# Reading one more chunk back in the third pass of a graph kernel, with the weights on ScalarE and the sums in two column tiles

**Profile.** How to read it: one execution, slowest core, us unless ns; L and a number is a source line. 1 busy time by engine, 2 the same in 40 slices (tenths; PEclk the granted TensorE clock), 3 DMA queues, 4 the chain that set the end, 5 groups by cost and what they waited for, 6 DMA issues and landing times. The chain is left out here.

```text
span 8663.8 us, 218504 instructions
## 1 busy us (share of the span) xinstructions
PE 6230.9 (72%) x64450; PEld 5437.6 (63%) x64450; DVE 5273.5 (61%) x25185; ACT 2559.4 (30%) x6005; POOL 6268.3 (72%) x6512
## 2 busy tenths in 40 slices
PE   4888888888888666666666666666666667777776
PEld 3777777777777555555555555555555556666665
DVE  8999999999998633333333333333333367777777
ACT  3444444444444422222222222222222211111112
POOL 6766766666666577777777777777777767777775
PEclk8999999999999655555555555555555589999999
DMA  3211211111222644444444444444444456666664
GB/s 112 56 56 56 57 56 56 56 56 56 56 56 52 171 113 112 113 114 112 113 114 112 113 113 112 113 113 112 113 113 112 114 159 178 178 178 178 178 178 140
DMA packets 903947, 942.64 MB, mean 109 GB/s; under 512 B 301996, under 2 KB 744230, under 8 KB 903658
## 3 DMA queue, kind: packets, MB, share of 16 engines
q0 software_dynamic: 261520, 544.21, 22.6%
q1 hardware_dynamic: 353577, 254.51, 10.5%
q10 hardware_dynamic: 288818, 143.56, 5.9%
HBM read 769.12 MB, written 175.69 MB: 109 GB/s over the span
## 5 line engine op out<-in xcount | busy, mean ns | idle before, releaser
L620 POOL DMA_INDIRECT arena<-table,idx x4444 | 4258.7, 958 | 1381.3 <-issue 1353.1
L632 POOL DMA_INDIRECT arena<-in_x_dram,idx x1944 | 1851.0, 952 | 843.2 <-issue 589.5
L1447 DVE TENSOR_TENSOR arena<-psum,arena 128x512 f32<-128x512 f32 x404 | 279.4, 692 | 2256.6 <-DMA arena<-table,idx 2249.6
L842 PE MATMUL psum<-ident,arena 128*40 128x128 f32 x3248 | 760.5, 414 | 1183.1 <-DVE arena L1204 1183.1
L974 ACT ACTIVATE arena<-psum 128x294 bf16<-128x294 f32 x2608 | 1087.3, 417 | 1497.3 <-PE psum L736 1363.8
L779 PE MATMUL psum<-arena,y_all 128*128 128x96 bf16 x15876 | 1450.4, 213 | 0.0
L850 PE MATMUL psum<-arena 40*128 40x64 f32 x6464 | 1402.6, 408 | 0.4
L850 PEld LDWEIGHTS psum<-arena 40*128 40x128 f32 x6464 | 1347.6, 317 | 44.6 <-ACT arena L1041 14.9
L842 PEld LDWEIGHTS psum<-ident,arena 128*40 128x40 f32 x3248 | 435.8, 144 | 1385.0 <-issue 1231.3
L779 PE MATMUL psum<-arena 128*128 128x96 bf16 x7938 | 1299.2, 214 | 0.0
L779 PEld LDWEIGHTS psum<-arena,y_all 128*128 128x128 bf16 x15876 | 1224.1, 103 | 45.2
(11 more groups left out here) (217 smaller groups left out, 8377.6 us busy)
## 6 DMA issues: line engine op xcount, KB each, us to landing
edge_rows<-arena ACTq DMA_DIRECT2D x404, 320.0 KB, 2.9
arena<-edge_rows SPq DMA_DIRECT2D x404, 320.0 KB
arena<-table,idx POOLq DMA_INDIRECT x4444
arena<-src_lo SPq DMA_DIRECT2D x406, 160.0 KB
arena<-in_x_dram,idx POOLq DMA_INDIRECT x1944
arena<-x_pad SPq DMA_DIRECT2D x162, 64.0 KB
x_part<-arena ACTq DMA_DIRECT2D x162, 64.0 KB
table<-arena SPq DMA_DIRECT2D x14, 672.0 KB, 4.9
```

The costliest lines, as they stand in the source:

```text
L620: pool.indirect_dma_start(out=place[:, s, u, :], out_offset=None, in_=table, in_offset=bass.IndirectOffsetOnAxis(idx[:, s, u:u + 1], 0)).t ...
L632: pool.indirect_dma_start(out=rows0[:, k % SLOTS0, u, :], out_offset=None, in_=x, in_offset=bass.IndirectOffsetOnAxis(idx0[:, q:q + 1], 0) ...
L842: last = nc.tensor.transpose(oh_psum(at % 2)[:, u * P:(u + 1) * P], onehot[:, at, u, :], ident[:, :])
```

**Old kernel.**

| what | value |
|---|---|
| median of three runs | 8665.05 us (8660.79 to 8665.48) |
| profiled execution, its own time | 8666.1 us |
| its span | 8663.8 us |
| busy over the span | PE 72%, PEld 63%, DVE 61%, ACT 30%, POOL 72% |
| busy from 7200 to 8500 us (in pass 3), of 1300 us | PE 964.47, PEld 843.30, DVE 937.14, ACT 171.92, POOL 993.12 us |
| granted TensorE clock there | 1.00 of full speed |
| granted TensorE clock from 3100 to 6800 us (pass 2) | 0.52 |
| DMA share, traffic from 7200 to 8500 us | 0.61, 178 GB/s |

**Task.**

```python
x = _layernorm(x + _L0_gnn_ref(x, W1, b1, W2, src, dst))
# second layer
edge_weight = sigmoid(gelu(concat(x[row], x[col]) @ mlp_w1 + mlp_b1) @ mlp_w2 + mlp_b2)[:, 0]
ew_f = concat([edge_weight, ones(n)])
deg = segment_sum(ew_f, col_f)
dinv = where(deg > 0, rsqrt(deg), 0.0)
norm = dinv[row_f] * ew_f * dinv[col_f]
out = segment_sum((x @ conv_w)[row_f] * norm[:, None], col_f) + conv_b
x = _layernorm(x + out)
```

**Patch.** Six chunks of a batch are stored and read back, two are gathered. VectorE makes the one-hot and the weights, and eight ScalarE activations with a per-row scale multiply the one-hot chunk by chunk. The sums of even and odd chunks go to two column tiles of TensorE (output rows 0 to 39 and 64 to 103 of one PSUM bank); ScalarE copies both, and the turning becomes a product with two stacked identities, which adds the two as it turns. The candidates of the look-up take two PSUM banks a turn, and the sums two banks in all. The window is read without a bounds check at run time. (Some semaphores of other passes are merged as well.)

```diff
-KEPT = 5
+KEPT = 6
+TILE = 64
+TILES = 2
 ...
-        sums_sb = scratch[0:WIN, o4:o4 + 2 * C].rearrange("w (b c) -> w b c", b=2)
+        TALL = (TILES - 1) * TILE + WIN
+        sums_sb = scratch[0:TALL, o4:o4 + 2 * C].rearrange("w (b c) -> w b c", b=2)
+        stacked = scratch[:, o5:o5 + WIN]
 ...
         def candidates(q, u):
-            return psum[:, 4 + q, u * NT:(u + 1) * NT]
+            return psum[:, 2 + 2 * q + u // 3, (u % 3) * NT:(u % 3 + 1) * NT]
 ...
# TensorE, weighted_sums and turn_sums
-                pe.wait_ge(s_copied, c * SLOTS + (s + 1))
+                pe.wait_ge(s_copied, c * SLOTS + (s + 3))
                 for u in range(UNITS):
-                    last = nc.tensor.matmul(psum[0:WIN, s, 0:C], onehot[:, s, u, :], rows2[:, s, u, :],
-                                            start=(u == 0), stop=(u == UNITS - 1))
+                    o = u % TILES * TILE
+                    last = nc.tensor.matmul(psum[o:o + WIN, s % 2, 0:C], onehot[:, s, u, :], rows2[:, s, u, :],
+                                            start=(u < TILES), stop=(u >= UNITS - TILES), tile_position=(0, o))
 ...
-                nc.tensor.transpose(psum[:, 6 + s % 2, 0:WIN], sums_sb[:, s % 2, :], ident[0:WIN, 0:WIN])\
-                    .then_inc(s_turned, 1)
+                nc.tensor.matmul(psum[:, 6 + s % 2, 0:WIN], sums_sb[:, s % 2, :], stacked[0:TALL, :],
+                                 start=True, stop=True).then_inc(s_turned, 1)
 ...
# ScalarE
+            def scale(count, s):
+                act.wait_ge(s_wt, count)
+                for u in range(UNITS):
+                    last = nc.scalar.activation(onehot[:, s, u, :], onehot[:, s, u, :], ACT.Copy, scale=weight[:, s, u:u + 1])
+                last.then_inc(p2.onehot, 1)
 ...
-                    nc.scalar.activation(sums_sb[:, s % 2, :], psum[0:WIN, s, 0:C], ACT.Copy).then_inc(s_copied, 1)
+                    nc.scalar.activation(sums_sb[:, s % 2, :], psum[0:TALL, s % 2, 0:C], ACT.Copy).then_inc(s_copied, 1)
+                    scale(c * SLOTS + (s + 2), (s + 1) % SLOTS)
 ...
# VectorE, weigh
-                make_onehot(b, m).then_inc(p2.chain, 1)
+                make_onehot(b, m)
 ...
-                w = window(b, m - 1) if m else None
+                w = load_offset(b, m - 1) if m else None
                 dve.wait_ge(s_sel, c * SLOTS + (m + 3))
                 nc.vector.tensor_tensor(weight[:, s, 0:KEPT], dinv_src[:, s, :], kept_meta[:, s, 0, :], ALU.mult)\
-                    .then_inc(p2.chain, 1)
-                dve.wait_ge(p2.chain, c * (2 * SLOTS) + (2 * m + 2))
-                nc.vector.tensor_tensor(onehot[:, s, :, :], onehot[:, s, :, :],
-                                        weight[:, s, :].unsqueeze(2).to_broadcast([P, UNITS, WIN]),
-                                        ALU.mult).then_inc(p2.onehot, 1)
+                    .then_inc(s_wt, 1)
```

More of the change, by code:

```diff
@@ L229, in graph_kernel @@
         o4 = o3 + KEPT * NT
-        sums_sb = scratch[0:WIN, o4:o4 + 2 * C].rearrange("w (b c) -> w b c", b=2)
-        assert o4 + 2 * C <= 5 * BLK
+        TALL = (TILES - 1) * TILE + WIN
+        sums_sb = scratch[0:TALL, o4:o4 + 2 * C].rearrange("w (b c) -> w b c", b=2)
+        o5 = o4 + 2 * C
+        stacked = scratch[:, o5:o5 + WIN]
+        assert o5 + WIN <= 5 * BLK
         taken0 = [0]
@@ L318, in graph_kernel, with __init__ @@
         class Pass:
-            def __init__(self, name):
-                self.idx_full = sems(f"{name}_idx_full", SLOTS)
-                self.rows_full = sems(f"{name}_rows_full", SLOTS)
+            def __init__(self, name, loads=SLOTS, slots=SLOTS):
+                self.idx_full = sems(f"{name}_idx_full", loads)
+                self.rows_full = sems(f"{name}_rows_full", slots)
                 self.onehot = sem(f"{name}_onehot_ready")
@@ L328, in __init__ @@
                 self.done = sem(f"{name}_done")
-        p0, p1, p2 = Pass("p0"), Pass("p1"), Pass("p2")
+        p0, p1, p2 = Pass("p0", HALVES, SLOTS0), Pass("p1"), Pass("p2")
         s_dwin = sems("p1_dst_window_full", SLOTS)
@@ L348, in graph_kernel @@
         s_cmin = sem("s_chunk_minima_ready")
-        s_cms = sem("s_chunk_minima_stored")
-        s_cmb = sem("s_chunk_minima_spread")
+        s_cmb = sem("s_chunk_minima_stored_and_spread")
         s_xin = sems("s_x_block_loaded", XBUF)
@@ L393, in graph_kernel @@
         s_copied = sem("p2_sums_copied")
+        s_wt = sem("p2_weights_ready")
+        s_stack = sem("p2_stacked_identity")
         s_turned = sem("p2_sums_turned")
@@ L433, in candidates @@
         def candidates(q, u):
-            return psum[:, 4 + q, u * NT:(u + 1) * NT]
-        assert KEPT * NT <= 512
+            return psum[:, 2 + 2 * q + u // 3, (u % 3) * NT:(u % 3 + 1) * NT]
+        assert 3 * NT <= 512 and KEPT <= 6
         def degrees(sp, p, row, n):
@@ L478, in _ @@
             sp.wait_ge(s_cmin, 1)
-            sp.dma_start(chunk_min.rearrange("(c g) u -> g c u", g=P), chunk_lo).then_inc(s_cms, 16)
-            sp.wait_ge(s_cms, 16)
+            sp.dma_start(chunk_min.rearrange("(c g) u -> g c u", g=P), chunk_lo).then_inc(s_cmb, 16)
+            sp.wait_ge(s_cmb, 16)
             sp.wait_ge(s_pv, 1)
@@ L914, in turn_sums @@
                 pe.sem_inc(s_gate)
-                nc.tensor.transpose(psum[:, 6 + s % 2, 0:WIN], sums_sb[:, s % 2, :], ident[0:WIN, 0:WIN])\
-                    .then_inc(s_turned, 1)
+                nc.tensor.matmul(psum[:, 6 + s % 2, 0:WIN], sums_sb[:, s % 2, :], stacked[0:TALL, :],
+                                 start=True, stop=True).then_inc(s_turned, 1)
             pe.sem_inc(s_turned, 2)
+            pe.wait_ge(s_stack, 1)
+            for q in range(2):
+                nc.tensor.matmul(psum[:, q, 0:C], zeros[:, :], zeros[:, :], start=True, stop=True)
             for j in range(AHEAD):
@@ L1070, in copy_meta @@
                                      ACT.Copy).then_inc(s_meta, 1)
+            def scale(count, s):
[3 more added lines that the diff above has]
+                last.then_inc(p2.onehot, 1)
             copy_meta(0, 0)
+            scale(1, 0)
             with act.Fori(0, end, NB) as c0, act.Fori(0, NB) as b:
@@ L1141, in _ @@
                                               gmin_t[0:m, c:c + 1], None, ALU.mult))
-            dve.wait_ge(s_cmb, 16)
+            dve.wait_ge(s_cmb, 32)
             chunk_base = by_block[:, 0:NB0, 0:DCH]
@@ L1200, in window, with load_offset @@
                 return dve.value_load(win_cur[0:1, bass.ds(b * SLOTS + s, 1)], min_val=0, max_val=NPAD)
+            def load_offset(b, s):
+                return nc.values_load(win_cur[0:1, bass.ds(b * SLOTS + s, 1)], engines=[mybir.EngineType.DVE], min_val=0,
+                                      max_val=NPAD, skip_runtime_bounds_check_because="windows are kept within 0 and NPAD")
             def make_onehot(b, s):
@@ L1503, in _ @@
             dve.wait_ge(s_s2c, NBLK)
+            nc.vector.tensor_tensor(stacked, ident[:, 0:WIN], ident[:, TILE:TILE + WIN], ALU.add).then_inc(s_stack, 1)
             dve.sem_inc(p2.added, SLOTS)
@@ L1559, in _ @@
             end_pass(p2, 1)
+            dve.wait_ge(p2.onehot, end * SLOTS + 1)
             n2 = [0]
```

**Predicted.** Pass 3, bound by GpSimd's gathers at 3.89 us a step, would become bound by a two-step ring of 7.2 us, 3.6 a step; 0.27 us less over 404 steps is about 110 us, giving 8560 us, range 8450 to 8740.

**Outcome.** Change in run time: +0.77%.

The kernel after takes 8729.66 us (median of three, 8728.41 to 8732.47): slower, with a ratio of 1.0077 (95% interval 1.0054 to 1.0100), 64.6 us more.

A forecast was written before the change was run, and what follows sets the result against it.

The forecast's parts named there:

- its list of rings: Pass 3 with two gathers: a two-step ring at 3.6 us a step and a shorter ring at 3.4.
- its pricing of TensorE's stages at full clock throughout: Pass 3: start of sums to add, 3.01 us before, put at about 2.3 with the sums halved from 1.91.
- Dropping one of three gathers did free GpSimd: Pass 3: with two gathers GpSimd needs 2.6 us a step instead of 3.89, and another ring takes over.
- one of two steps: Pass 3 ring from sums through add, weights and scaling to sums: 7.2 us with hand-overs, 3.6 a step.
- one over the sums, their copy and the scalings: Pass 3, shorter ring in ScalarE's order: sums 1.0, copy 0.27, scaling 2.0 us, giving 3.4 us.
- its 0.27 us a step: Pass 3: time saved per step, over 404 steps about 110 us.
- The column tiles overlap: TensorE in pass 3: two column tiles side by side should halve the 1.91 us of sums.
- Eight scalings were put at 2.0 us: ScalarE in pass 3: 0.25 us for each 40-column scaling, estimated from 0.40 us for 128 columns with two operands.
- Pass 2 hid its larger store: Pass 2 stores a fifth more, which its gathers should hide.
- The way to the other side that the forecast named: Pass 3: tiles not overlapping, sums stay 1.91 us, ring 8.15 us, 4.07 a step, kernel 8740 us; slower overall given 0.31.

**Why the prediction was wrong.**

The forecast was 8560 us (8450 to 8740), faster; the kernel took 8729.66 us, slower. The time lies inside the range, the direction is wrong. Two steps of the forecast failed: its list of rings, which lacked the one that set the pace, and its pricing of TensorE's stages at full clock throughout.

**The main cause is that the weights are applied by ScalarE.** With everything else of the change kept and only the multiplication put back on VectorE, the kernel took 8333.08 us, 0.9614 of the kernel before (8672.94 us on that chip). The eight scalings turn a gain of 3.9% into a loss of 0.8%. A step took 3.05 us with the multiplication on VectorE, whose instructions then fill the step (970 of 1000 us busy), and 4.04 us with the scalings. Of the 0.99 us between them 0.55 lie in rings that the forecast had listed: it put their pace at 3.6 us a step, and it measured 3.60 with the two other causes removed. The rest came in two ways that it had not priced, 0.21 us by the clock and, with the clock held, 0.23 us by a ring; the trace and three further runs show them.

**First, a ring that the forecast did not list.** Dropping one of three gathers did free GpSimd, as forecast: it went from issue after issue to waiting 644 us for indices. The forecast then looked for the next bound and gave two rings, one of two steps (TensorE's sums, its look-up of `dinv` and its turning of the sums, VectorE's add and weights, ScalarE's scalings; 3.6 us a step) and one over the sums, their copy and the scalings (3.4 us). It left out, with no reason given, ScalarE's copy of the step's meta data (edge weights and tile numbers of the sources), two instructions of 0.2 us. But this copy stands behind the eight scalings in ScalarE's program, and in the trace it starts only as they end, while VectorE's six picks of `dinv` for the next step wait for it and the next scalings wait for the picks. Scalings 1.86 us, copies to 0.19 us behind them, picks and weights from there to 1.75 us later, and a hand-over make 3.83 us a step. In the kernel before, the same copy stood behind one copy of 0.27 us and was done 1.46 us before the picks began. With TensorE's clock held up by extra products, 259 of 260 steps took between 3.80 and 3.85 us; with the copy made one step earlier as well, the step fell to 3.60 us. A new ring of 3.83 against an old bound of 3.87 us leaves nothing of the gain.

**Second, the clock.** The forecast took TensorE's durations as they stood at full clock. Before, the granted clock in this pass was 1.00 (2.4 GHz); after, its mean was 0.88, with stretches at 1.2 GHz. In the kernel after, the sums took 1.07 us instead of 1.91, and TensorE stood 1.5 us idle ahead of them, for the scalings. Where the clock was low, the sums took 1.93 us and the look-up 1.65 instead of 0.98, and the steps 4.2 to 4.9 us. The mean came to 4.04 us, 0.2 above the ring. Ten extra products a step whose result nobody reads, put into that idle time, brought the clock back to 1.00, the step to 3.83 us and the kernel to 0.9976 of the one before. So the clock's dips cost about 1% of the time, and with the clock held the change is 0.2% faster, not slower. The Trainium skill, TensorE: Matmul & The Clock Gate, "What's actually happening", says that the default state is throttled and that activity releases the throttle; the run with the extra products agrees, 1.00 against 0.88.

**The two work together.** Copying the meta data one step earlier, without the extra products, gave 0.9996 of the kernel before and a clock of 0.85; half of the steps fell to 3.0 to 3.7 us, and 82 of 258 took more than 4.2. With the earlier copy and the extra products together the clock was 1.00, no step took more than 4.2 us, the step was 3.60 us in the mean and the kernel 0.9869 of the one before: this is the pace that the forecast had worked out for its ring of two steps, 3.6 us a step, at the clock that it had assumed. The kernel with both took 8559 us, where 8560 was forecast for the change; that the two agree to 1 us is partly luck, as the kernel before took 8 us more on that chip. The forecast's own sum is also loose by as much: its 0.27 us a step goes with 3.87 us before, which the window from 7200 to 8500 us gives, and not with the 3.89 that it read for the gathers.

**What was right.** The column tiles overlap: 1.91 us became 1.07, where the forecast had said about half. The Trainium skill, TensorE: Matmul & The Clock Gate, "Measured speedup vs the span model", gives 2.38 times for three column tiles of other shapes. Two gave 1.91 / 1.07 = 1.79 times here. Eight scalings were put at 2.0 us and take 1.86. The Trainium skill, ScalarE: Activation LUTs, "What ACT_TABLE_LOAD costs", gives 186 ns and 0.833 ns an element for an activation, 93 ns more for a per-row operand, and an overlap of 93 ns between neighbours: an estimate of 312 ns for one of 40 columns and of 1.85 us for eight. The trace shows 314 ns and 1.86 us, and agrees. Pass 2 hid its larger store: it ended 4 us earlier.

**The way to the other side that the forecast named**, column tiles that do not overlap, came to 8740 us, close to what was measured, but for a reason that did not occur: that the measured time lies inside the range is luck.

It stays open what share the shorter sums and the longer wait ahead of them have in the clock's fall. The shorter sums alone did not lower it: with the multiplication back on VectorE, TensorE's work a step is the same, its wait ahead of the sums was 0.86 us instead of 1.47, and the clock was 1.00. No run has the longer wait with the old sums.

**What to carry to other kernels.**

When work moves to an engine that had idle time, write out its whole instruction order around the new work, the short copies too, and for each ask who waits for it: 0.2 us of copying behind 1.86 us of scaling closed a ring of 3.83 us. Share of busy time does not show this; ScalarE was busy for 57% of this pass (744 of 1300 us) and, with VectorE's picks, set its pace. When TensorE is given less to do or more to wait for, price its stages at half clock too, and look at the granted clock before you read the gain.

**What was not expected of the hardware.**

Extra work made the kernel faster: 0.61 us of products a step that nobody reads took the granted clock from 0.88 to 1.00 and the kernel from 1.0077 to 0.9976 of the one before. The same pass with less waiting on ScalarE (the earlier meta copy alone) had a lower clock, 0.85, not a higher one, and 82 of 258 steps over 4.2 us instead of 86 of 320.
